# Layer 2 attention in row tiles: GpSimd alone norms the values, and the third quarter of the values is loaded and normed ahead of the keys

## The chip, the cores and the metric

The kernel runs on one core of a Trainium2 chip. The core has a matrix engine (PE, with PEld for its weight loads), a vector engine (DVE), a scalar engine (ACT), GpSimd (POOL) and a synchronising engine (SP), which here issues nearly all DMA transfers. The 16 DMA engines of the core move the data. The metric is the device time of one execution in microseconds, as the median of several. Smaller is better.

## The reference, cut to what matters

The program is a four-layer stack of cross attention and feed-forward blocks over 16 batches of 56 tokens with 128 features. The change touches only the attention of layer 2. For each batch:

```python
xn = _ln(x, ln1_s, ln1_b)
cn = _ln(context, lnc_s, lnc_b)            # context: 1500 rows of 128
q, (k, v) = xn @ Wq, split(cn @ Wkv)        # 16 heads of 64
k = concat(null_k, k); v = concat(null_v, v)   # 1501 keys
attn = softmax(where(mask, (q * scale) @ k.T, -max))
out = (attn @ v) @ Wo
return _ln(out, lno_s, lno_b)
```

The weights are folded (query times key weights, value times output weights), so the raw context, once normalised, serves as both keys and values. A value row is normalised as x * rstd - mean * rstd, which is one product and one addition with two scalars per row (tile VST holds them).

## The kernel before, in words

**Tiles.** The queries of a batch are 16 heads by 56 tokens = 896 rows, in 7 tiles of 128 rows (RT = 7), 112 tiles in all (TILES). The 1500 keys are 125 positions by 12 chunks (NCH = 12). The 125 positions are cut into four windows of 32, 32, 32 and 29 positions (WINDOWS = 4, LAST_KEYS = 29), so a window is a quarter of the values: 12 blocks of 32 (or 29) keys, 48 blocks in all. The tile V ("L2values") holds the values of one batch, with each block copied four times, once in each group of 32 partitions. There is one V and no second buffer.

**TensorE.** Step n of its loop runs scores(n), 4 products of 128x384 (line 1636), and then weigh(n - 8), one seventh of the product of probabilities and values (lines 1655): 7 blocks in four row tiles of the array, 56 matmul records, and 6 blocks (48 records) in the seventh step of a batch. Steps 0 to 6 of a batch read windows 0, 1, 1, 2, 2, 3, 3 for the last of their blocks. So window 2 is wanted first by step 3, and window 3 by step 5.

**Loads, on SP (lines 1550 to 1620).** load_values(b, w) overwrites a window of V. It waits until the last step of batch b - 1 that reads it is done (steps 1, 3, 5 and 6 for windows 0 to 3), and then issues four DMAs, one for each group of partitions: 32 rows of 6144 bytes for windows 0 to 2, 29 rows for window 3. In iteration b SP issues, in order: keys of b + 1 (after the last scores of batch b - 1), window 2 and window 3 of batch b - 1, window 0 of batch b, the moments of b + 2 (two broadcasts of 750 KB), window 1 of batch b, and the mask of b + 2 (after ACT has turned the mask of b + 1, which leaves its buffer free).

**Norms.** POOL norms the keys (lines 1721, 1723) and writes the null column (line 1728). The 12 blocks of each window are normed by three engines: 5 by POOL (line 1731), 3 by DVE (line 1858), 4 by ACT (line 1787). DVE and ACT do so at the end of the steps n that values_due names: windows 0 to 3 of batch b at n = 7b + 6, 7b + 8, 7b + 10 and 7b + 11, each behind a wait for the window's DMAs. Weigh waits for the three semaphores v_pool, v_act and v_dve. With the offset of 8 steps, window 1 is normed one step before weigh(b, 1) wants it, window 2 one step before weigh(b, 3), and window 3 two steps before weigh(b, 5).

**DVE and ACT in a step.** DVE: maximum(n) (line 1849), turn(n - 1) (the transpose, line 1866, which waits for weigh(n - 8)), invert(n) (line 1871). ACT: exp(n) (line 1776), scale(n) (line 1781), and once in a batch mask(b + 1) (lines 1801, 1804) and take_heads (line 1793).

Of the kernel before, what the change touches and what calls it, by code (L numbers as in the profile page):

```python
# [13 lines left out]
P = 128  # L14
# [1380 lines left out]
RT = 7  # L1395
# [7 lines left out]
WORK_COLUMNS = 2 * SM_COLUMNS + CELLS  # L1403
LAG = RT + 1
KEY_COLUMNS = S2 + 3
POOL_CHUNKS, DVE_CHUNKS, ACT_CHUNKS = range(5), range(5, 8), range(8, NCH)


class WideAhead:
# [63 lines left out]
def attention_16_wide_heads(nc, k, src, ahead):  # L1473
# [8 lines left out]
    with ExitStack() as ctx:  # L1482
# [1 line left out]
        PS = ctx.enter_context(nc.psum_tensor(name + "ps", [P, 8, BANK], F32))  # L1484
        s = semaphores(ctx, nc, name, LN_SEMS + " folded_q folded_q_ready folded_v folded_v_ready bias_filled bias_ready q_filled q_act q_dve "
                       "values_loaded0 values_loaded1 values_loaded2 values_loaded3 mask_loaded null_rows null_column constants margins mask_ready "
                       "v_zeroed stats_zeroed stats_spread offsets_ready v_pool v_act v_dve moments_filled moments_ready moments_stored slot_ready keys_loaded0 keys_loaded1 spread_loaded keys_moved keys_scaled "
                       "scores_filled max_done exp_done rinv_ready scaled turned pv_done heads_ready out_filled out_ready dve_chain")
        s2 = semaphores(ctx, nc, name + "o", LN_SEMS)
        values_loaded = (s.values_loaded0, s.values_loaded1, s.values_loaded2, s.values_loaded3)  # L1490
# [40 lines left out]
        def block_cells(a, b, block):  # L1531
# [2 lines left out]
            if b % 2 == 0:  # L1534
                return of.rearrange("p (g r t n) -> p g r t n", g=RT, r=RT, t=RT)[:, g, r]
            return of.rearrange("p (t r g n) -> p t r g n", t=RT, r=RT, g=RT)[:, :, r, g]

        def values_due(n):
            if n < WINDOWS:
                return [(0, n)]  # L1540
            b, t = divmod(n - RT - 6, RT)
            return [(b + 1, (0, 2, 4, 5).index(t))] if 0 <= b and b + 1 < B and t in (0, 2, 4, 5) else []

        def step_blocks(g):
            return range(RT * g, min(RT * g + RT, BLOCKS))
# [3 lines left out]
        @block.sync  # L1549
        def _(sp):  # L1550
            def load_values(b, w):
                if b:
                    last_step = (NCH * w + NCH - 1) // RT
                    sp.wait_ge(s.pv_done, RT * (b - 1) + last_step + 1)
                else:
                    sp.wait_ge(s.v_zeroed, 1)
                n = BW if w < WINDOWS - 1 else LAST_KEYS
                for a in range(4):
                    sp.dma_start(V[a * BW:a * BW + n, w * NCH:(w + 1) * NCH, :], src["ctx"][b][w * BW:w * BW + n]
                                 ).then_inc(values_loaded[w], 16)  # L1560

            def load_mask(b):
                if b:
                    sp.wait_ge(s.mask_ready, 2 * b)
                sp.dma_start(MR[:], src["mask_full"][b].partition_broadcast(P)).then_inc(s.mask_loaded, 16)

            def load_keys(b):
                if b < 2:
                    sp.wait_ge(s.slot_ready, 2 * b + 2)
                else:  # L1570
                    sp.wait_ge(s.scores_filled, RT * (b - 1))
                for rows in (slice(0, TT), slice(TT, P - 1)):
                    sp.dma_start(KT[rows, b % 2, 0:S2], src["ctxT"][b][rows]).then_inc(keys_loaded[b % 2], 16)

            def load_moments(b):
                if b == 1:
                    sp.wait_ge(s.q_filled, 2 * H)
                if b:
                    sp.wait_ge(s.keys_scaled, b)
                for x, to in enumerate((MEAN[:], scale_of(b))):  # L1580
                    sp.dma_start(to, scratch[x, b].rearrange("c n -> (c n)").partition_broadcast(P)).then_inc(s.spread_loaded, 16)

            load_mask(0)
            load_keys(0)
            sp.wait_ge(s.moments_ready, 1)
            sp.dma_start(scratch.rearrange("k (h b) c n -> (b c) (k h) n", h=2), MOMENTS).then_inc(s.moments_stored, 16)
            sp.wait_ge(ahead.s.means_ready, 1)
            sp.wait_ge(ahead.s.spread, B)
            sp.wait_ge(s.stats_zeroed, 1)
            sp.wait_ge(s.moments_stored, 16)  # L1590
            load_moments(0)
            for x, of in enumerate((ahead.means, rs)):
                for w in range(WINDOWS):
                    n = BW if w < WINDOWS - 1 else LAST_KEYS
                    for a in range(4):
                        sp.dma_start(VST[a * BW:a * BW + n, x, w], of[w * BW:w * BW + n]).then_inc(s.stats_spread, 16)
            load_values(0, 0)
            for a in range(4):
                at = a * BW + LAST_KEYS
                sp.dma_start(V[at:at + 1, BLOCKS - 1, :], k.ident[P - 1:P, :]).then_inc(s.null_rows, 16)  # L1600
            load_values(0, 1)
            load_keys(1)
            load_values(0, 2)
            load_values(0, 3)
            load_moments(1)
            load_mask(1)
            load_moments(2)
            load_mask(2)
            for b in range(1, B + 1):
                ahead_of = b + 2 < B  # L1610
                if b + 1 < B:
                    load_keys(b + 1)
                if b >= 2:
                    load_values(b - 1, 2)
                    load_values(b - 1, 3)
                if b < B:
                    load_values(b, 0)
                if ahead_of:
                    load_moments(b + 2)
                if b < B:  # L1620
                    load_values(b, 1)
                if ahead_of:
                    load_mask(b + 2)

        @block.tensor
        def _(pe):
# [12 lines left out]
            def weigh(step):  # L1639
                b, g = divmod(step, RT)  # L1640
                if g == 0:
                    pe.wait_ge(s.turned, RT * b + RT)
                    if b:
                        pe.wait_ge(s.heads_ready, 4 * b)
                    else:
                        pe.wait_ge(s.max_done, LAG)
                        pe.wait_ge(s.null_rows, 64)
                blocks = step_blocks(g)
                groups = WINDOWS * b + blocks[-1] // NCH + 1
                pe.wait_ge(s.v_pool, groups)  # L1650
                pe.wait_ge(s.v_act, groups)
                pe.wait_ge(s.v_dve, groups)
                for n in blocks:
                    for a in range(4):
                        last = nc.tensor.matmul(PS[:, 4 + a, 0:RT * BW], V[a * BW:(a + 1) * BW, n, :], block_cells(a, b, n),  # L1655
                                                start=n == 0, stop=n == BLOCKS - 1, tile_position=(a * BW, 0))
                last.then_inc(s.pv_done, 1)
# [56 lines left out]
        def _(pool):  # L1714
# [10 lines left out]
            def normalise_values(b, w):  # L1725
                pool.wait_ge(values_loaded[w], 64 * (b + 1))
                blocks = slice(w * NCH, (w + 1) * NCH)
                nc.gpsimd.tensor_copy(V[:, blocks, P - 1:P], NULL[:, blocks].unsqueeze(2))  # L1728
                for c in POOL_CHUNKS:
                    x = V[:, w * NCH + c, 0:P - 1]  # L1730
                    last = nc.gpsimd.tensor_scalar(x, x, VST[:, 1, w, b, c:c + 1], VST[:, 0, w, b, c:c + 1], ALU.mult, ALU.add)  # L1731
                last.then_inc(s.v_pool, 1)

            for u in range(2):
                nc.gpsimd.memset(KT[:, u, :], 0.0).then_inc(s.slot_ready, 1)
# [21 lines left out]
            normalise_values(0, 2)  # L1757
            normalise_values(0, 3)
            for b in range(1, B + 1):
                if b + 1 < B:  # L1760
                    normalise_keys(b + 1)
                if b >= 2:
                    normalise_values(b - 1, 2)
                    normalise_values(b - 1, 3)
                if b < B:
                    normalise_values(b, 0)
# [4 lines left out]
        def _(act):  # L1771
# [7 lines left out]
            def scale(m):  # L1779
                act.wait_ge(s.rinv_ready, m + 1)  # L1780
                nc.scalar.mul(SM[:, m % 2, 0:NPR], SM[:, m % 2, 0:NPR], rinv[:, m % 4:m % 4 + 1]).then_inc(s.scaled, 1)  # L1781

            def normalise_values(b, w):
                act.wait_ge(values_loaded[w], 64 * (b + 1))
                for c in ACT_CHUNKS:
                    x = V[:, w * NCH + c, 0:P - 1]
                    last = nc.scalar.activation(x, x, ACT.Identity, bias=VST[:, 0, w, b, c:c + 1], scale=VST[:, 1, w, b, c:c + 1])  # L1787
                last.then_inc(s.v_act, 1)

            def take_heads(b):  # L1790
                act.wait_ge(s.pv_done, RT * b + RT)
# [31 lines left out]
            for n in range(TILES + LAG):  # L1823
# [6 lines left out]
                    scale(n)  # L1830
                if t == (2 if b == 0 else 5) and b + 1 < B:
                    mask(b + 1)
                if n == 0:
                    act.wait_ge(s.offsets_ready, 1)
                for v in values_due(n):
                    normalise_values(*v)

        @block.vector
        def _(dve):
            link = Chain(dve, s.dve_chain)  # L1840

            def maximum(m):
# [3 lines left out]
                if m >= 2:  # L1846
# [3 lines left out]
                                               PS[:, bank:bank + 4, 0:NCH * BW],  # L1850
                                               MA[:, m // RT % 2].rearrange("p w c n -> p w (c n)"), 1.0, BIG[:],
                                               ALU.add, ALU.min, nmax[:, m % 4:m % 4 + 1]).then_inc(s.max_done, 1)

            def normalise_values(b, w):
                dve.wait_ge(values_loaded[w], 64 * (b + 1))
                for c in DVE_CHUNKS:
                    x = V[:, w * NCH + c, 0:P - 1]
                    last = nc.vector.tensor_scalar(x, x, VST[:, 1, w, b, c:c + 1], VST[:, 0, w, b, c:c + 1], ALU.mult, ALU.add)  # L1858
                last.then_inc(s.v_dve, 1)

            def turn(m):
                b, t = divmod(m, RT)
# [28 lines left out]
            for n in range(TILES + LAG):  # L1891
# [3 lines left out]
                    turn(n - 1)  # L1895
                if n < TILES:
                    invert(n)
                for v in values_due(n):
                    normalise_values(*v)
            for x in range(2):  # L1900
                dve.wait_ge(s.out_filled, x + 1)
                nc.vector.tensor_scalar(OUT[:, x * HALF:(x + 1) * HALF], PS[:, 4 + x, 0:HALF], OB[:], None, ALU.add
# [835 lines left out]
```

## Time and profile before

| | |
|---|---|
| median of 3 runs | 2301.94 us (2300.39 to 2303.09) |
| profiled execution, its time | 2306.95 us |
| profiled execution, span of the trace | 2305.2 us |
| busy in the span: PE, DVE, ACT, POOL | 87%, 64%, 59%, 39% |
| layer 2 attention, main loop | about 895 to 1730 us of the span |
| matmuls of scores and of weigh (L1636, L1655), busy | 347.9 and 346.8 us |

The trace is of the profiled execution, 1.75 us shorter than its time. It runs 5.0 us above the median of the other three. Times of rows are microseconds from the start of the span.

### The profile page before, as it was taken

The page shows a single profiled execution, that of the slowest core. Times are in us where ns is not written, and L with a number is a line of the kernel's source. Part 1 is how long each engine was busy: PE and PEld are TensorE (multiplying, and loading weights), DVE is VectorE, ACT ScalarE, POOL GpSimd, SP SyncE. Part 2 cuts the span into 40 slices and gives each one's busy share as a digit, 9 for nine tenths or more (in the row PEclk, how much of TensorE's full clock was granted, in tenths as well). Part 3 has the DMA queues.
Part 4 walks back from the last instruction along what each step waited for, and adds up shares of the span by engine and source line. Part 5 has one row for each costly group of instructions (what it writes and reads, how often), then busy time and mean ns, then how long its engine had stood idle before and what let it go on. Part 6 is the DMA issues. An engine that isn't in the chain of part 4 may idle for free. (4 is left out here: it accounts for less than half of the span.)

```text
span 2305.2 us, 52296 instructions
## 1 busy us (share of the span) xinstructions
PE 2006.2 (87%) x21121; PEld 1412.6 (61%) x21121; DVE 1470.6 (64%) x2958; ACT 1351.8 (59%) x2425; POOL 903.1 (39%) x728
## 2 busy tenths in 40 slices
PE   6999999768997997788888878887867889999997
PEld 3777777557885454456565655655664447777774
DVE  5677778679984453656555555655623667777784
ACT  5778777536763223666656566656630367777763
POOL 6655654037771931324222233332120054344310
PEclk7999999779998999899999999999988989999997
DMA  6445544224522123343344433433210155444420
GB/s 169 140 136 155 140 142 125 66 66 127 147 80 57 37 70 104 100 124 105 101 127 111 113 101 107 121 100 100 72 45 10 52 147 148 134 131 137 135 77 9
DMA packets 105519, 240.03 MB, mean 104 GB/s; under 512 B 45688, under 2 KB 54928, under 8 KB 105024
## 3 DMA queue, kind: packets, MB, share of 16 engines
q1 hardware_dynamic: 105280, 236.69, 36.8%
q8 instruction: 168, 2.75, 0.5%
q14 instruction: 71, 0.58, 0.1%
HBM read 155.38 MB, written 0.65 MB: 68 GB/s over the span
## 5 line engine op out<-in xcount | busy, mean ns | idle before, releaser
L1655 PE MATMUL L2ps<-L2work,L2values 32*128 32x224 f32 x6144 | 346.8, 375 | 86.9 <-ACT L2values L1787 64.7
L1636 PE MATMUL L2ps<-L2keys,L2qz 128*128 128x384 f32 x896 | 347.9, 532 | 64.8 <-DVE L2negmax L1849 64.8
L1655 PEld LDWEIGHTS L2ps<-L2work,L2values 32*128 32x128 f32 x6144 | 308.0, 198 | 151.0 <-issue 119.6
L1866 DVE STREAM_TRANSPOSE L2work<-L2work 128x1568 f32<-128x1568 f32 x112 | 202.8, 1811 | 187.5 <-PE L2ps L1655 186.7
L1636 PEld LDWEIGHTS L2ps<-L2keys,L2qz 128*128 128x128 f32 x896 | 170.1, 200 | 205.5 <-DVE L2negmax L1849 72.5
L1781 ACT ACTIVATE L2work<-L2work,L2rinv 128x1536 f32<-128x1536 f32 x112 | 176.6, 1577 | 188.2 <-DVE L2rinv L1871 188.2
L1849 DVE CUSTOM_DVE_ANT_0 L2work<-L2ps,L2maskadd,L2big 128x1536 f32<-128x1536 f32 x112 | 203.3, 1815 | 70.4 <-PE L2ps L1636 65.0
L654 ACT ACTIVATE L3probsT<-L3ps 128x448 f32<-128x448 f32 x384 | 196.1, 547 | 70.5 <-PE L3ps L511 65.9
L654 ACT ACTIVATE L0probsT<-L0ps 128x448 f32<-128x448 f32 x384 | 198.3, 552 | 47.9 <-PE L0ps L511 46.8
L1776 ACT ACTIVATE L2work<-L2work,L2negmax 128x1536 f32<-128x1536 f32 x112 | 175.6, 1568 | 69.6 <-DVE L2negmax L1849 69.6
L1728 POOL COPY L2values<-L2null_column 128x12 f32<-128x12 f32 x64 | 13.2, 206 | 475.9 <-DMA L2values<-in_ctx 459.7
L798 DVE TENSOR_REDUCE L0partmax<-L0ps 112x1 f32<-112x1000 f32 x128 | 153.4, 1199 | 58.8 <-PE L0ps L484 56.7
L798 DVE TENSOR_REDUCE L3partmax<-L3ps 112x1 f32<-112x1000 f32 x128 | 153.4, 1198 | 57.1 <-PE L3ps L484 55.0
L1731 POOL TENSOR_SCALAR L2values<-L2values,L2value_stats 128x127 f32<-128x127 f32 x320 | 146.8, 471 | 0.0
L511 PEld LDWEIGHTS L0ps<-L0query_stack,L0key_stack 99*128 99x128 bf16 x1536 | 110.6, 99 | 56.7 <-issue 13.6
L511 PEld LDWEIGHTS L3ps<-L3query_stack,L3key_stack 98*128 98x128 bf16 x1536 | 110.5, 99 | 55.0 <-issue 14.0
L1787 ACT ACTIVATE L2values<-L2values,L2value_stats 128x127 f32<-128x127 f32 x256 | 104.4, 479 | 61.0 <-DMA L2values<-in_ctx 61.0
L511 PE MATMUL L0ps<-L0query_stack,L0key_stack 99*128 99x112 bf16 x1536 | 133.9, 214 | 0.4 <-ACT L0probsT L654 0.4
L511 PE MATMUL L3ps<-L3query_stack,L3key_stack 98*128 98x112 bf16 x1536 | 133.3, 214 | 0.0
L605 POOL TENSOR_TENSOR L3keys<-L3keys,L3key_parts 128x1500 f32<-128x1500 f32 x16 | 48.6, 3037 | 193.0 <-ACT L3key_parts L701 193.0
L1858 DVE TENSOR_SCALAR L2values<-L2values,L2value_stats 128x127 f32<-128x127 f32 x192 | 58.7, 362 | 82.7 <-DMA L2values<-in_ctx 82.7
L793 DVE TENSOR_REDUCE L0partmax<-L0ps 112x1 f32<-112x500 f32 x128 | 86.2, 673 | 32.8 <-PE L0ps L476 32.8
(484 smaller groups left out, 4061.2 us busy)
## 6 DMA issues: line engine op xcount, KB each, us to landing
L2values<-in_ctx SPq DMA_DIRECT2D x192, 192.0 KB, 6.2
L0key_stack<-L0key_parts SPq DMA_DIRECT2D x192, 187.5 KB
L3key_stack<-L3key_parts SPq DMA_DIRECT2D x192, 187.5 KB
L0ctxT<-in_ctxT SPq DMA_DIRECT2D x16, 750.0 KB, 4.3
L1rawT<-in_ctxT SPq DMA_DIRECT2D x16, 750.0 KB, 6.6
L2mean_spread<-L_moments SPq DMA_DIRECT2D x16, 750.0 KB, 7.3
L3ctxT<-in_ctxT SPq DMA_DIRECT2D x16, 750.0 KB, 4.5
L2wqk<-L_moments SPq DMA_DIRECT2D x15, 750.0 KB, 24.3
```

The source lines that it names most:

```text
L511: last = nc.tensor.matmul(PS[:, bank, c * TT:(c + 1) * TT], KS[:, h % 4, tau, key_columns(4 * j + c)], QS[:, h % 4, tau, :], start=True, s ...
L654: ins = nc.scalar.activation(PT[:, h % 2, 4 * j:4 * j + 4, tau, :], PS[:, bank, 0:HALF].rearrange("p (c n) -> p c n", c=4), ACT.Exp)
L793: nc.vector.tensor_reduce(PM[:, h % 2, tau, 0:1], PS[0:TT, 0, 0:500], AX.X, ALU.max).then_inc(s.m0_done, 1)
L798: nc.vector.tensor_reduce(PM[:, h % 2, tau, 1:2], PS[0:TT, 1:3, 0:500], AX.XY, ALU.max).then_inc(s.m12_done, 1)
L1636: last = nc.tensor.matmul(PS[:, score_bank(m) + w, 0:NCH * BW], tile_rows(m), key_window(b, w), start=True, stop=True)
L1655: last = nc.tensor.matmul(PS[:, 4 + a, 0:RT * BW], V[a * BW:(a + 1) * BW, n, :], block_cells(a, b, n), start=n == 0, stop=n == BLOCKS - 1, ...
L1731: last = nc.gpsimd.tensor_scalar(x, x, VST[:, 1, w, b, c:c + 1], VST[:, 0, w, b, c:c + 1], ALU.mult, ALU.add)
L1776: nc.scalar.activation(SM[:, m % 2, 0:NPR], SM[:, m % 2, 0:NPR], ACT.Exp, bias=nmax[:, m % 4:m % 4 + 1], scale=-1.0, accum_out=ssum[:, m % ...
L1781: nc.scalar.mul(SM[:, m % 2, 0:NPR], SM[:, m % 2, 0:NPR], rinv[:, m % 4:m % 4 + 1]).then_inc(s.scaled, 1)
L1787: last = nc.scalar.activation(x, x, ACT.Identity, bias=VST[:, 0, w, b, c:c + 1], scale=VST[:, 1, w, b, c:c + 1])
L1849: nc.vector.tensor_tensor_reduce(SM[:, m % 2, 0:NPR].rearrange("p (w n) -> p w n", w=WINDOWS), PS[:, bank:bank + 4, 0:NCH * BW], MA[:, m / ...
L1866: nc.vector.transpose(turned_cells(b, t), SM[:, m % 2].rearrange("p (g r n) -> p g r n", g=RT, n=BW)).then_inc(s.turned, 1)
```

## The change

DVE and ACT norm no values any more: their normalise_values functions, values_due and the two calls in their loops go. POOL norms all 12 blocks of each window with the same instruction as before. Weigh waits for the one semaphore values_ready in place of three. On SP and on POOL, window 2 of batch b - 1 comes ahead of the keys of batch b + 1.

```diff
-POOL_CHUNKS, DVE_CHUNKS, ACT_CHUNKS = range(5), range(5, 8), range(8, NCH)
...
             for b in range(1, B + 1):
                 ahead_of = b + 2 < B
+                if b >= 2:
+                    load_values(b - 1, 2)
                 if b + 1 < B:
                     load_keys(b + 1)
                 if b >= 2:
-                    load_values(b - 1, 2)
                     load_values(b - 1, 3)
...
-                pe.wait_ge(s.v_pool, groups)
-                pe.wait_ge(s.v_act, groups)
-                pe.wait_ge(s.v_dve, groups)
+                pe.wait_ge(s.values_ready, groups)
...
-                for c in POOL_CHUNKS:
+                for c in range(NCH):
                     x = V[:, w * NCH + c, 0:P - 1]
                     last = nc.gpsimd.tensor_scalar(x, x, VST[:, 1, w, b, c:c + 1], VST[:, 0, w, b, c:c + 1], ALU.mult, ALU.add)
-                last.then_inc(s.v_pool, 1)
+                last.then_inc(s.values_ready, 1)
...
             for b in range(1, B + 1):
+                if b >= 2:
+                    normalise_values(b - 1, 2)
                 if b + 1 < B:
                     normalise_keys(b + 1)
                 if b >= 2:
-                    normalise_values(b - 1, 2)
                     normalise_values(b - 1, 3)
...
-            def normalise_values(b, w):
-                act.wait_ge(values_loaded[w], 64 * (b + 1))
-                for c in ACT_CHUNKS:
...
-            def normalise_values(b, w):
-                dve.wait_ge(values_loaded[w], 64 * (b + 1))
-                for c in DVE_CHUNKS:
...
-                for v in values_due(n):
-                    normalise_values(*v)
```

## Rows read from the trace of the kernel before

**Rows 1.** Groups by line, 880 to 1760 us (busy, mean ns, idle before).

```profile
L1731 POOL TENSOR_SCALAR L2values<-L2values,L2value_stats 128x127 f32<-128x127 f32 x320 | 146.8, 471 | 0.0
L1787 ACT ACTIVATE L2values<-L2values,L2value_stats 128x127 f32<-128x127 f32 x256 | 104.4, 479 | 61.0 <-DMA L2values<-in_ctx 61.0
...
L1721 POOL TENSOR_TENSOR L2keys<-L2keys,L2mean_spread 127x1500 f32<-127x1500 f32 x15 | 46.4, 3094 | 126.2 <-DMA L2keys<-in_ctxT 89.9 <-DMA L2wqk<-L_moments 36.3
```

**Rows 2.** Waits, 880 to 1760 us (total, times, longest).

```profile
POOL L2values L1728 <- DMA L2values<-in_ctx: 459.7, 32, 28.1
...
DVE L2values L1858 <- DMA L2values<-in_ctx: 82.7, 14, 25.0
...
PE L2ps L1655 <- ACT L2values L1787: 64.7, 27, 2.4
```

**Rows 3.** Timeline of PE, part of a batch (start, us, what, idle before).

```profile
1213.86 2.93 PE L1655 MATMUL L2ps<-L2work,L2values 32*128 32x224 f32 x56 [2.39 <-ACT L2values L1787]
...
1226.59 5.49 PE L1636 MATMUL L2ps<-L2keys,L2qz 128*128 128x384 f32 x8 [4.09 <-DVE L2negmax L1849]
1232.01 3.10 PE L1655 MATMUL L2ps<-L2work,L2values 32*128 32x224 f32 x56
1235.05 2.91 PE L1636 MATMUL L2ps<-L2keys,L2qz 128*128 128x384 f32 x8
1237.88 2.55 PE L1655 MATMUL L2ps<-L2work,L2values 32*128 32x224 f32 x48
```

**Rows 4.** Timeline of POOL: first instruction of a window, with its idle time.

```profile
1021.87 0.20 POOL L1728 COPY L2values<-L2null_column 128x12 f32<-128x12 f32 x1 [26.17 <-DMA L2values<-in_ctx]
...
1173.69 0.20 POOL L1728 COPY L2values<-L2null_column 128x12 f32<-128x12 f32 x1 [26.63 <-DMA L2values<-in_ctx]
...
1181.08 0.21 POOL L1728 COPY L2values<-L2null_column 128x12 f32<-128x12 f32 x1 [2.49 <-DMA L2values<-in_ctx]
...
1223.98 0.20 POOL L1728 COPY L2values<-L2null_column 128x12 f32<-128x12 f32 x1 [25.62 <-DMA L2values<-in_ctx]
...
1676.44 0.21 POOL L1728 COPY L2values<-L2null_column 128x12 f32<-128x12 f32 x1 [28.08 <-DMA L2values<-in_ctx]
...
1719.33 0.20 POOL L1728 COPY L2values<-L2null_column 128x12 f32<-128x12 f32 x1 [23.92 <-DMA L2values<-in_ctx]
```

**Rows 5.** Timeline of SP: mask, keys, and window 3 of the next batch.

```profile
1181.43 0.35 SPq L1565 DMA_DIRECT2D L2mask<-in_mask_full  x1
1181.82 0.91 SPq L1573 DMA_DIRECT2D L2keys<-in_ctxT  x2
...
1187.47 4.69 SPq L1559 DMA_DIRECT2D L2values<-in_ctx  x4
```

**Rows 6.** DMA issues, 880 to 1760 us (KB each, median us to landing).

```profile
L2values<-in_ctx SPq DMA_DIRECT2D x188, 192.0 KB, 6.2
...
L2values<-in_ctx SPq DMA_DIRECT2D x64, 174.0 KB
```

**Rows 7.** Stretches (engines' busy time, then PE clock, DMA share, GB/s).

```profile
990.00:994.00 4.00, 2.90 (x12) 1.40 (x8) 3.81 (x6) 2.68 (x5) 3.92 (x5) 1.00 0.06 26
...
1002.00:1006.00 4.00, 4.00 (x51) 2.86 (x44) 2.87 (x5) 1.71 (x3) 0.00 (x0) 1.00 0.99 297
```

**Rows 8.** Timeline of PE, start and end of the stage.

```profile
934.44 10.61 PE L1636 MATMUL L2ps<-L2keys,L2qz 128*128 128x384 f32 x24 [15.75 <-DVE L2negmax L1849]
...
1684.44 5.20 PE L1655 MATMUL L2ps<-L2work,L2values 32*128 32x224 f32 x104
...
1721.92 7.86 PE L1655 MATMUL L2ps<-L2work,L2values 32*128 32x224 f32 x104 [13.34 <-POOL L2values L1731]
```

**Rows 9.** Timeline of ACT: exp of tiles 3, 4 and 5.

```profile
929.86 1.56 ACT L1776 ACTIVATE L2work<-L2work,L2negmax 128x1536 f32<-128x1536 f32 x1
...
934.76 1.56 ACT L1776 ACTIVATE L2work<-L2work,L2negmax 128x1536 f32<-128x1536 f32 x1
...
938.43 1.58 ACT L1776 ACTIVATE L2work<-L2work,L2negmax 128x1536 f32<-128x1536 f32 x1 [0.20 <-DVE L2negmax L1849]
```

More of the change, by code:

```diff
@@ L1486, in attention_16_wide_heads @@
                        "values_loaded0 values_loaded1 values_loaded2 values_loaded3 mask_loaded null_rows null_column constants margins mask_ready "
-                       "v_zeroed stats_zeroed stats_spread offsets_ready v_pool v_act v_dve moments_filled moments_ready moments_stored slot_ready keys_loaded0 keys_loaded1 spread_loaded keys_moved keys_scaled "
+                       "v_zeroed stats_zeroed stats_spread offsets_ready values_ready moments_filled moments_ready moments_stored slot_ready keys_loaded0 keys_loaded1 spread_loaded keys_moved keys_scaled "
                        "scores_filled max_done exp_done rinv_ready scaled turned pv_done heads_ready out_filled out_ready dve_chain")
@@ L1536, in block_cells @@
             return of.rearrange("p (t r g n) -> p t r g n", t=RT, r=RT, g=RT)[:, :, r, g]
[L1538 to L1542, printed above, removed]
         def step_blocks(g):
@@ L1781, in scale @@
                 nc.scalar.mul(SM[:, m % 2, 0:NPR], SM[:, m % 2, 0:NPR], rinv[:, m % 4:m % 4 + 1]).then_inc(s.scaled, 1)
-            def normalise_values(b, w):
-                act.wait_ge(values_loaded[w], 64 * (b + 1))
-                for c in ACT_CHUNKS:
-                    x = V[:, w * NCH + c, 0:P - 1]
-                    last = nc.scalar.activation(x, x, ACT.Identity, bias=VST[:, 0, w, b, c:c + 1], scale=VST[:, 1, w, b, c:c + 1])
-                last.then_inc(s.v_act, 1)
             def take_heads(b):
@@ L1832, in _ @@
                     mask(b + 1)
-                if n == 0:
-                    act.wait_ge(s.offsets_ready, 1)
-                for v in values_due(n):
-                    normalise_values(*v)
         @block.vector
@@ L1852, in maximum @@
                                                ALU.add, ALU.min, nmax[:, m % 4:m % 4 + 1]).then_inc(s.max_done, 1)
-            def normalise_values(b, w):
-                dve.wait_ge(values_loaded[w], 64 * (b + 1))
-                for c in DVE_CHUNKS:
-                    x = V[:, w * NCH + c, 0:P - 1]
-                    last = nc.vector.tensor_scalar(x, x, VST[:, 1, w, b, c:c + 1], VST[:, 0, w, b, c:c + 1], ALU.mult, ALU.add)
-                last.then_inc(s.v_dve, 1)
             def turn(m):
@@ L1897, in _ @@
                     invert(n)
-                for v in values_due(n):
-                    normalise_values(*v)
             for x in range(2):
```

## The prediction, made before the changed kernel was run

> **What bounds the kernel now.** The page and the groups by line come first: only the layer 2 attention can move, so the rest of the argument stays between 880 and 1760 us. I read the waits of that stretch first. TensorE waits 64.7 us in 27 waits for ACT's share of the norms, but POOL waits 459.7 us and DVE 82.7 us for the transfers of the values themselves [rows 2]. That is the first thing to see: most of the waiting behind the norms is not for an engine that norms, but for data.
>
> The stretch that decides is window 3 of each batch. In the timeline of POOL its first instruction comes at 1173.69 and 1223.98, each after some 26 us of idleness, and 1021.87 to 1676.44 are thirteen such arrivals apart, 50.35 us each [rows 4]. Call the arrival L. SP issued the four transfers of the window that arrives at 1223.98 at 1187.47 [rows 5], so it took 36.5 us, where a window of 32 rows lands in 6.2 us [rows 6]. The windows of the trace say why: at 990 to 994 us the DMA share is 0.06, one sixteenth, at 26 GB/s, while in a burst it is 0.99 at 297 GB/s [rows 7]. So the 29-row transfers go one after another through a single DMA engine. Four times 174 KB [rows 6] at 26 GB/s is 27.4 us, and what is left of the 36.5 us is what lies ahead of them in that engine's queue and the bursts that slow it down. The shares of later transfers queue behind: window 1 of the next batch lands at 1181.08, 7.4 us after L, and the mask is issued at 1181.43 [rows 4, 5]. In a period of 50.4 us that DMA engine has only a pause of about 2 us (from 1181.1 to the first packet, some 1.7 us behind the issue at 1181.43 by my reading; the 1.7 cancels in what follows). TensorE needs less: its two matmul groups are busy 347.9 + 346.8 = 694.7 us in 16 batches, 43.4 us a batch, cold stretches included. **The loop is bound by one DMA engine, and by what gates its next work, not by the norms.**
>
> The Trainium skill has the rule for this ("DMA: Bandwidth & Descriptors", section "Why a DMA increments its semaphore by 16 and not by 1"): a transfer is spread over the largest number of engines up to 16 that divides its slowest dimension, and 29 rows leave one. By this rule, the trace agrees with its share of 0.06; the rule adds that 15 rows (the second part of the keys) use 15 engines, which no row here separates.
>
> **The change part by part.**
>
> *Norms leave ACT and DVE.* ACT loses 104.4 us of work and POOL gains 7 blocks a window, 448 more at 0.471 us or less [rows 1]. POOL then has 64 windows at 12 blocks. One window costs 0.2 us for the copy and 12 blocks at 0.45 (I take the first of them at the start of the next, a little under the mean of 0.471 [rows 1], which counts overlap), so 5.6 us. With four windows and two passes over the keys of 3.1 us each [rows 1] that makes 28.6 us of the 50 in a batch, so POOL doesn't become the bound. For windows 0, 1 and 2 the norm ends many microseconds before weigh asks for it, in place of one step before. TensorE's waits of 2.39 us behind ACT [rows 2, 3] and its wait behind DVE of 4.09 us [rows 3] are gone. They buy nothing: what TensorE saves early in the batch it spends waiting for window 3, whose loads start from the same gates.
>
> *The gate of the next round moves.* Count from L. Before, ACT norms, then does exp, scale and mask, and SP issues mask, keys and window 2 from L + 7.74 (1181.43) [rows 4, 5]; window 3 follows at L + 13.8 (1187.47), while that DMA engine is still busy with what was just issued. Now the mask no longer waits for L: ACT is through with it while TensorE waits for window 3, so mask is in the queue before L. But window 2 stands first in SP's order and waits for weigh(b, 5), and the keys, which could otherwise go ahead, are queued behind it on SP. Weigh(b, 5) starts at L + 5.65 (POOL alone, 5.6, and 0.05 for the semaphore) and takes 2.93 us warm [rows 3]: window 2 is issued at L + 8.7. The mask was part of what had to go first, 128 rows of 1500 bytes, some 0.5 us at burst rate with its start, so against before the single DMA engine resumes later by 8.7 - 7.74 - 0.5 = **+0.45 us a period** if the clock stays up.
>
> *It will not stay up.* TensorE now gathers its idle time in one piece: a period of some 53 us less 40 to 42 of work (seven steps of 2.93 and 2.83, and the cold stretch) is 11 to 12 us before weigh(b, 5). Rows after long waits: after 4.09 us eight scores matmuls take 5.49 in place of 2.91, a loss of 2.6 [rows 3]; after 15.75 us, 24 take 10.61 in place of 3 x 2.83 = 8.5, a loss of 2.1; after 13.34 us, 104 weigh matmuls take 7.86 in place of 5.20, a loss of 2.7 [rows 8]. The granted clock is 1.2 in place of 2.4 GHz for that time. I take 2.2 us, all of it inside weigh(b, 5), so window 2 is issued at L + 10.9 and a period grows by **2.65 us**. The bounds are 0 (then 0.45 a period) and 2.9 (weigh wholly at 1.2 GHz) plus 1 for the steps to window 3's gate, together 4.3. Weigh(b, 6) ends at 5.65 + 2.93 + 2.2 + 2.85 + 2.5 = L + 16.1, against L + 10.9 + 6 (1.5 MB of window 2 and keys, 5.1 us at 297 GB/s [rows 7], and some more outside the peak) for the queue, so the queue sets window 3's start, but only just.
>
> By the Trainium skill's rule ("TensorE: Matmul & The Clock Gate", section "What's actually happening") an idle TensorE falls back to 1.2 GHz and work that follows runs at that level at first; 2.9 us in place of my 2.2 in each period would be the sum by it, 8 us more in all.
>
> *Sum.* Twelve periods at 2.65 are 31.8. The next has no keys or moments in the queue and hangs on weigh(13, 6) alone: L + 16.1 against 13.8 before when the scores ahead of it ran warm [rows 4, 5], and up to 2.6 later when they ran cold [rows 3], so +1. From 1676.44 to 1719.33, weigh(14, 6) ends at 1689.64 (1684.44 + 5.20), L + 13.2 [rows 4, 8]; now L + 16.1, so +2.9. At the end weigh(15, 5) starts at 1721.92, 2.6 after 1719.33 [rows 4, 8]; now 5.65, so +3.1. At the start, where tile 3 waits for a mask as before, ACT and DVE lose their norms: exp of tile 3 comes 1.5 us earlier, and from it to tile 4's is 3.7 in place of 4.9 us (929.86 to 934.76, then 938.43) [rows 9]: -2.7. Together **+36 us**: 2306.95 + 36 = 2343 for the profiled execution. That execution is 5.0 above the median, so the median goes from 2301.94 to **2338 us**.
>
> **The rivals.**
>
> *The clock stays up* (weigh warm after the pause): 12 x 0.45 = 5.4, nearly nothing for the last two gates (L + 13.9 in place of 13.2 to 15), +3.1, -2.7: +6 us, 2308. All rows after waits beyond 4 us speak against it. 0.11, evenly on both sides of 0.2%.
>
> *TensorE's waits were the bound: faster.* If the slow landing of window 3 shrank, because its transfers were slow only for what TensorE and ACT did beside them, the period would fall to TensorE's 40 us or so: up to 13 x 10 = 130 us less, 2170. It decides once window 3 lands within about 25 us of its issue. The share of 0.06 in stretches with no other traffic speaks against it. 0.04. A milder case: the bursts fall differently on the single DMA engine's 27.4 us and spare 1 us or more in each period beyond the 2.65. 0.04, around 2290.
>
> *Window 2 ahead helps after all*: if that DMA engine didn't have a backlog when window 3 is issued, only weigh(b, 6) would count, L + 16.1 against 13.8 before, 2.3 a period: 2334, in the likeliest case's range.
>
> *POOL becomes the bound.* It would have to slow down from 0.45 to over 0.9 us a block beside DVE. Its mean of 0.471 was taken beside the same transposes [rows 1]. Slower by a further 3 us at each L would give 2338 + 45 = 2380. 0.05.
>
> *No difference that counts* (the later gate is absorbed by lighter contention): 0.06, 2302.
>
> **How the numbers follow.** The measurement tells a change from none at about 0.2%, 4.6 us. The likeliest case has 0.70 and reaches from 2320 (a loss of 1 us a period) to 2358 (4.3 a period). Faster by over 0.2%: 0.08. Within: 0.06 and half of the warm case, 0.12. Slower: 0.80. The range from 2308 to 2354 leaves out the faster cases, the unchanged one, the POOL case and the far end of the likeliest.
>
> **What would show it.** In the trace after: POOL's arrivals of window 3 some 53 us apart in place of 50.4; no wait of weigh for ACT or DVE; one idle stretch of TensorE of some 11 us a batch, ended by POOL's last norm of window 3; weigh(b, 5) at about 5 us; the issue of window 2 at L + 11, with the keys right behind, and the mask well before L; POOL busy with values for some 350 us in place of 146.8 [rows 1]. The prediction is wrong if the period is below 50 us, if window 3 lands much sooner than 35 us after its issue, or if weigh(b, 5) runs warm.

## The result, and the profile after

| | before | after |
|---|---|---|
| median | 2301.94 us (5 runs, 2300.39 to 2309.06) | 2317.64 us (5 runs, 2315.11 to 2322.28) |
| profiled execution, time and span | 2306.95, 2305.2 us | 2315.11, 2313.3 us |

The ratio is 1.0065, with a 95% interval of 1.0045 to 1.0085: some 15 us slower. The prediction had the sign and most of the mechanism, and 36 us for the size, more than twice what was measured.

The groups by line of the changed kernel, 880 to 1760 us, as on its page (busy, mean ns, idle before), show the work where it was meant to go:

```profile
L1647 PE MATMUL L2ps<-L2work,L2values 32*128 32x224 f32 x6144 | 353.8, 381 | 160.1 <-POOL L2values L1723 154.3
...
L1723 POOL TENSOR_SCALAR L2values<-L2values,L2value_stats 128x127 f32<-128x127 f32 x768 | 343.8, 474 | 0.0
```

Its waits in the same stretch (total, times, longest):

```profile
POOL L2values L1720 <- DMA L2values<-in_ctx: 373.8, 21, 27.5
...
PE L2ps L1647 <- POOL L2values L1723: 154.3, 15, 17.3
```

27 waits for ACT [rows 2] have become 15 for POOL, one in each batch but the first, and they are longer in all (154.3 us in place of 64.7). POOL is named because it came last, but in 21 waits POOL itself waited 373.8 us for the values. Its timeline gives the arrivals of window 3, L:

```profile
1017.73 0.20 POOL L1720 COPY L2values<-L2null_column 128x12 f32<-128x12 f32 x1 [23.54 <-DMA L2values<-in_ctx]
...
1173.66 0.20 POOL L1720 COPY L2values<-L2null_column 128x12 f32<-128x12 f32 x1 [23.32 <-DMA L2values<-in_ctx]
...
1225.30 0.20 POOL L1720 COPY L2values<-L2null_column 128x12 f32<-128x12 f32 x1 [23.58 <-DMA L2values<-in_ctx]
...
1585.79 0.20 POOL L1720 COPY L2values<-L2null_column 128x12 f32<-128x12 f32 x1 [21.75 <-DMA L2values<-in_ctx]
...
1684.88 0.20 POOL L1720 COPY L2values<-L2null_column 128x12 f32<-128x12 f32 x1 [27.50 <-DMA L2values<-in_ctx]
...
1727.49 0.20 POOL L1720 COPY L2values<-L2null_column 128x12 f32<-128x12 f32 x1 [20.61 <-DMA L2values<-in_ctx]
```

The first twelve arrivals are eleven full periods: (1585.79 - 1017.73) / 11 = 51.64 us. In the kernel before, the first is in [rows 4] and the twelfth is this row of the same view, so (1582.69 - 1021.87) / 11 = 50.98 us:

```profile
1582.69 0.21 POOL L1728 COPY L2values<-L2null_column 128x12 f32<-128x12 f32 x1 [26.87 <-DMA L2values<-in_ctx]
```

So a period grew by 0.66 us, where the sum had 2.65. (These are the periods of one execution of each kernel, 8.2 us apart in time; the medians are 15.7 us apart, so in a typical execution the growth may be somewhat more.) One of them on PE, to be read against [rows 3]:

```profile
1165.54 2.91 PE L1630 MATMUL L2ps<-L2keys,L2qz 128*128 128x384 f32 x8
1179.26 5.61 PE L1647 MATMUL L2ps<-L2work,L2values 32*128 32x224 f32 x56 [10.81 <-POOL L2values L1723]
1184.80 3.16 PE L1630 MATMUL L2ps<-L2keys,L2qz 128*128 128x384 f32 x8
1187.89 2.55 PE L1647 MATMUL L2ps<-L2work,L2values 32*128 32x224 f32 x48
```

and on SP, against [rows 5]:

```profile
1170.88 0.35 SPq L1558 DMA_DIRECT2D L2mask<-in_mask_full  x1
1184.92 1.70 SPq L1552 DMA_DIRECT2D L2values<-in_ctx  x4
1186.67 0.90 SPq L1566 DMA_DIRECT2D L2keys<-in_ctxT  x2
```

TensorE is idle once a batch, here for 10.81 us. Step 5 starts at L + 5.60 (1179.26) and runs cold, 5.61 us. Window 2 is issued at L + 11.26, with the keys right behind it, and the mask 2.8 us before L. This is one of the coldest batches. Over the eleven periods step 5 took 4.30 to 5.61 us, 4.87 on the mean, and window 2 was issued at L + 9.97 to L + 11.27, 10.54 on the mean. All this was forecast. What was not: from the issue of window 2 the next arrival is only 41.1 us off on the mean, where the sum had 42.1.

The batch that the prediction read in the kernel before was not a typical one either. There window 2 went out at L + 9.08, right behind the keys. So it did in four of the eleven periods; in the other seven it waited for step 5 and went out at L + 9.95 to L + 11.36, as here, where L is 1530.86:

```profile
1542.22 1.70 SPq L1559 DMA_DIRECT2D L2values<-in_ctx  x4
```

The mean of the eleven is L + 10.12. So the issue of window 2 itself came only 0.42 us later by the change (10.54), and the next arrival followed it by 41.1 us in place of 40.9. What lay ahead of window 2 in the kernel before, mask and keys from L + 7.74, is what the sum priced too low.

### The profile page after: what moved, and what is told of

It reads as the page before. It is cut to its first block and busy times, and to the rows that moved or that the text cites. A ratio compares the mean times of both kernels' runs of the same rounds, so it can differ in the third digit from the quotient of the medians.

```text
span 2313.3 us, 52183 instructions
## 1 busy us (share of the span) xinstructions
PE 1985.5 (86%) x21121; PEld 1406.5 (61%) x21121; DVE 1417.7 (61%) x2766; ACT 1256.2 (54%) x2169; POOL 1098.4 (47%) x1176
## 5 line engine op out<-in xcount | busy, mean ns | idle before, releaser
L1647 PE MATMUL L2ps<-L2work,L2values 32*128 32x224 f32 x6144 | 353.8, 381 | 160.1 <-POOL L2values L1723 154.3
L1647 PEld LDWEIGHTS L2ps<-L2work,L2values 32*128 32x128 f32 x6144 | 312.8, 202 | 223.5 <-POOL L2values L1723 163.5
L1630 PE MATMUL L2ps<-L2keys,L2qz 128*128 128x384 f32 x896 | 327.1, 507 | 20.4 <-DVE L2negmax L1831 20.4
L1723 POOL TENSOR_SCALAR L2values<-L2values,L2value_stats 128x127 f32<-128x127 f32 x768 | 343.8, 474 | 0.0
L1630 PEld LDWEIGHTS L2ps<-L2keys,L2qz 128*128 128x128 f32 x896 | 160.7, 189 | 150.8 <-issue 30.8
L1720 POOL COPY L2values<-L2null_column 128x12 f32<-128x12 f32 x64 | 13.6, 212 | 390.3 <-DMA L2values<-in_ctx 373.8
L605 POOL TENSOR_TENSOR L3keys<-L3keys,L3key_parts 128x1500 f32<-128x1500 f32 x16 | 48.6, 3036 | 192.5 <-ACT L3key_parts L701 192.5
L605 POOL TENSOR_TENSOR L0keys<-L0keys,L0key_parts 128x1500 f32<-128x1500 f32 x16 | 48.6, 3039 | 130.1 <-ACT L0key_parts L701 130.1
L793 DVE TENSOR_REDUCE L0partmax<-L0ps 112x1 f32<-112x500 f32 x128 | 86.2, 673 | 31.8 <-PE L0ps L476 31.8
L793 DVE TENSOR_REDUCE L3partmax<-L3ps 112x1 f32<-112x500 f32 x128 | 86.2, 673 | 29.8 <-PE L3ps L476 29.8
## 6 DMA issues: line engine op xcount, KB each, us to landing
L0key_stack<-L0key_parts SPq DMA_DIRECT2D x192, 187.5 KB
L3key_stack<-L3key_parts SPq DMA_DIRECT2D x192, 187.5 KB
```

Source lines behind the costliest of these rows:

```text
L605: nc.gpsimd.tensor_tensor(x, x, parts[:, 0], ALU.subtract).then_inc(s.parts_ready, 1)
L793: nc.vector.tensor_reduce(PM[:, h % 2, tau, 0:1], PS[0:TT, 0, 0:500], AX.X, ALU.max).then_inc(s.m0_done, 1)
L1630: last = nc.tensor.matmul(PS[:, score_bank(m) + w, 0:NCH * BW], tile_rows(m), key_window(b, w), start=True, stop=True)
```

## The experiments

Each kernel was timed against the kernel before in the same session. The ratios are to that kernel; the changed kernel's is 1.0065. Periods are means of the eleven full ones of one execution, read as above. None was taken twice, so a difference of 0.2 us says little.

| run | median us | ratio, interval | period us |
|---|---|---|---|
| changed, old order | 2313.60 | 1.0035 [1.0023, 1.0048] | 51.24 |
| before, new order | 2306.22 | 1.0006 [0.9993, 1.0019] | 51.03 |
| changed, 29 rows split | 2118.14 | 0.9187 [0.9167, 0.9207] | |
| changed, TensorE filled | 2297.67 | 0.9965 [0.9953, 0.9978] | 50.00 |
| before, 29 rows split | 2211.19 | 0.9598 [0.9571, 0.9624] | |
| before, no masks | 2290.83 | 0.9948 [0.9931, 0.9966] | 50.10 |
| changed, no masks | 2317.53 | 1.0061 [1.0039, 1.0083] | 51.45 |
| changed, DVE helps with window 3 | 2277.59 | 0.9889 [0.9867, 0.9911] | 48.52 |
| changed, mask in the burst | 2338.44 | 1.0136 [1.0111, 1.0162] | 53.22 |
| changed, split, old order | 2118.78 | 0.9184 [0.9162, 0.9207] | |

**The two halves of the change apart.** The changed kernel with the old order of SP and POOL:

```diff
-                if b >= 2:
-                    load_values(b - 1, 2)
                 if b + 1 < B:
                     load_keys(b + 1)
                 if b >= 2:
+                    load_values(b - 1, 2)
                     load_values(b - 1, 3)
```

> The changed kernel with the old order: keys ahead of window 2, on SP and POOL. My prediction held that the new order costs, because the keys' transfers wait on SP behind window 2's gate: without it keys and mask are queued before window 3 arrives (L), window 2 is issued at L + 11.3 as now, and the single DMA engine gets to window 3 at about L + 18.6 in place of 18.9, so some 0.3 us a period less and up to 1 us back for a burst that now falls on the tail of window 3: 2313 to 2325. Rival: the new order is what saved the 2 us a period that my prediction missed, because keys ahead of window 2 fill the DMA engines badly: then a period is about 2 us longer than in the changed kernel, 2340.

A ratio of 1.0035 and a period 0.40 us shorter than in the changed kernel: the new order costs a little, as the prediction had it (the two intervals, 1.0023 to 1.0048 and 1.0045 to 1.0085, just touch, so the amount is rough). The rival, with 2340 us, is out. The opposite, the kernel before with the new order alone:

> The kernel before with the new order alone (norms still on three engines). By my prediction's reasoning the keys are issued 1 to 2 us later behind window 2, and nothing is saved: 2302 to 2320. Rival (the order saves): window 2 and keys go through in 6.2 us in place of 9.8 for mask, keys and window 2, and the single DMA engine starts window 3 some 1 to 2 us sooner after L: 2280 to 2292.

No difference (1.0006; 51.03 against 50.98). So the order costs nothing that shows beside the three-engine norms and some 0.4 us a period beside POOL's, and the rest of the 0.66 belongs to the norms.

**The one DMA engine.** In both kernels:

```diff
                 for a in range(4):
-                    sp.dma_start(V[a * BW:a * BW + n, ...], src["ctx"][b][w * BW:w * BW + n])
+                    for lo, hi in ((0, BW),) if w < WINDOWS - 1 else ((0, 16), (16, LAST_KEYS)):
+                        sp.dma_start(V[a * BW + lo:a * BW + hi, ...], src["ctx"][b][w * BW + lo:w * BW + hi])
```

with waits of 128 in place of 64 for window 3. On the changed kernel:

> The changed kernel with each 29-row transfer of window 3 cut into 16 and 13 rows. If the one DMA engine that carries 29 rows is the bound, window 3 lands some 10 us after its issue, TensorE never waits for it, a batch takes TensorE's 39.6 us, and the stage ends some 185 us sooner: about 2130. If the 37 us came from contention or from the order of the queue and not from the split over engines, the time stays within 10 us of 2317.

It gives 2118 us, 8% under the kernel before and 8.6% under the changed one. Stretches of it (TensorE's busy time first, DMA share and GB/s last):

```profile
1200.00:1240.00 40.00, 40.00 (x442) 27.85 (x441) 25.88 (x30) 25.38 (x28) 27.71 (x54) 1.00 0.56 141
1240.00:1280.00 40.00, 40.00 (x446) 27.69 (x444) 25.78 (x28) 25.61 (x28) 28.77 (x54) 1.00 0.55 143
```

TensorE is busy without a gap and at 2.4 GHz, POOL 28 us in 40. The same bytes move, at some 142 GB/s in place of 109 in the eleven periods of the changed kernel. On the kernel before:

> The kernel before with each 29-row transfer of window 3 cut into 16 and 13 rows, as in the run on the changed kernel that gave 2118. With the one DMA engine relieved, what stays are TensorE's own waits behind ACT's norms, twice 2.4 us in a batch and some cold matmuls: a period of 44.5 to 46 us, 75 to 90 us less than now: 2210 to 2230, and then the change is worth 4 to 5% in such a kernel. Rival: the waits behind ACT only fill time that is lost anyway, and both split kernels come out within 1% of 2118.

It gives 2211 us. Its waits, 880 to 1660 us, keep the row of [rows 2] to the digit:

```profile
PE L2ps L1655 <- ACT L2values L1787: 64.7, 27, 2.4
```

So the whole change is worth 93 us (4.2%) in a kernel whose loads don't bind, and costs 15 us in this one. And once more with the old order:

> The changed kernel with window 3's transfers cut into 16 and 13 rows and the old order (keys ahead of window 2). With TensorE busy through the whole loop the order has nothing to decide: 2118 as with the new order, within 3 us. If keys ahead of window 2 delayed window 2 past its use, TensorE would wait again: 2125 or more.

2118.78 against 2118.14: with TensorE as the bound, the order decides nothing. So the 93 us belong to the norms, which without the new order cost some 8 us (1.0035) where the loads bind.

**The terms of a period.** The cold step 5:

```diff
+                if g == 5 and b and step + LAG < TILES:
+                    pe.wait_ge(s.max_done, step + LAG + 1)
+                    for _ in range(26):
+                        nc.tensor.matmul(PS[:, 0, 384:512], k.ident, k.ident, start=True, stop=True)
                 pe.wait_ge(s.values_ready, groups)
```

> The changed kernel with 26 extra matmuls on the identity, into columns of a scores bank that nothing reads, ahead of step 5 of batches 1 to 14: they add work of about 6 us where TensorE is idle and leave the results alone. If the cold step 5 (5.6 us in place of 2.9) sets the issue of the next window 2, window 2 goes out at L + 8.7 in place of 11.3 and a period is some 2.6 us shorter: about 2283. If the queue absorbs the later issue, the time stays at 2317. If the clock stays low all the same, 2317 too, but with step 5 still at 5.6 us.

```profile
1168.17 6.07 PE L1647 MATMUL L2ps<-const 128*128 128x128 f32 x52 [1.92 <-DVE L2negmax L1835]
1176.67 4.61 PE L1651 MATMUL L2ps<-L2work,L2values 32*128 32x224 f32 x56 [2.42 <-POOL L2values L1727]
```

In this batch the filler left 2.42 us of idleness, and step 5 was still partly cold, 4.61 us. So it was in three of the eleven periods. In the other eight it ran warm, as in the period with L = 1323.08:

```profile
1328.68 2.93 PE L1651 MATMUL L2ps<-L2work,L2values 32*128 32x224 f32 x56 [2.15 <-POOL L2values L1727]
```

The two kinds, side by side in one execution, are a clean measure of the term: with a warm step 5 window 2 was issued 1.4 to 1.7 us sooner and a period took 49.55 us on the mean, with a cold one 51.23. The delay passes into the period in full. What decides between the two kinds no run shows. The median fell by some 20 us. Work that computes nothing makes the kernel faster, so the clock term is real. The 2283 took the 5.61 us of the coldest batch for every batch, where the mean is 4.87, and all of them warm.

POOL's time alone for window 3. DVE takes blocks 5 to 11 of that window in the step where it waits for weigh of step 5 anyway:

```diff
+                if n >= RT + 6 and n % RT == 6:
+                    last_window(n // RT - 1)   # DVE: wait for window 3, norm blocks 5 to 11
                 if 0 < n <= TILES:
                     turn(n - 1)
```

> The changed kernel with 7 of the 12 blocks of window 3 normed by DVE, ahead of the transpose that waits for weigh of step 5 anyway. Step 5 then starts at L + 2.6 in place of 5.65, window 2 is issued 3 us sooner, and if this term of my sum holds as it stands a period is up to 3 us shorter, and the end 3 us sooner: 2280. If window 3 then waits for its own gate or for the burst ahead of it, part is lost: 2285 to 2300. Rival: POOL's longer norm costs nothing in the periods: 2314.

```profile
1170.54 0.20 POOL L1722 COPY L2values<-L2null_column 128x12 f32<-128x12 f32 x1 [22.25 <-DMA L2values<-in_ctx]
```

```profile
1173.25 4.86 PE L1649 MATMUL L2ps<-L2work,L2values 32*128 32x224 f32 x56 [7.05 <-POOL L2values L1725]
1178.04 2.92 PE L1630 MATMUL L2ps<-L2keys,L2qz 128*128 128x384 f32 x8
```

Step 5 starts at L + 2.71 in place of 5.60, and periods are 3.12 us shorter: this term, too, passes into the period in full. The kernel is 1.1% faster than the one before, and the best of those that leave the transfers as they are.

**The mask, the term that was mis-sized.** The masks of batches 3 to 15 not transferred, on the kernel before and on the changed one:

```diff
+                if b < 3:
                     sp.dma_start(MR[:], src["mask_full"][b].partition_broadcast(P)).then_inc(s.mask_loaded, 16)
...
-                act.wait_ge(s.mask_loaded, 16 * (b + 1))
+                act.wait_ge(s.mask_loaded, 16 * (min(b, 2) + 1))
```

> The kernel before, in which the masks of batches 3 to 15 are not transferred (the mask of batch 2 stays in its buffer; the waits of SP on mask_ready stay). Leaves out these 13 transfers. My prediction's sum took the mask for 0.5 us of what must go through before window 3: then 12 periods give 6 us, 2296 to 2300. Rival: the 1500-byte rows hold the single DMA engine for about 3 us, which is why 2 us a period of my sum were missing: 2265 to 2280.

> The changed kernel without the transfers of the masks of batches 3 to 15. Leaves out these 13 transfers. There the mask is queued before window 3 arrives and the DMA engines pause afterwards anyway, so nearly nothing: 0 to 0.7 us a period, 2309 to 2318, by both theories. If the mask cost 3 us in each period here too, 2280.

The mask costs the kernel before 0.88 us a period, and the changed kernel nothing that shows. The 2290.83 us of the first run lie between its two forecasts and meet neither; the second met its forecast. Stretches tell more. First the kernel before, whose window 3 came at 1173.69 (DMA share and GB/s last):

```profile
1183.00:1185.00 2.00, 2.00 (x10) 0.90 (x12) 1.83 (x5) 0.89 (x1) 0.52 (x2) 1.00 0.58 164
1185.00:1187.00 2.00, 2.00 (x44) 2.00 (x48) 1.82 (x2) 2.00 (x5) 0.00 (x0) 1.00 0.96 276
...
1189.00:1191.00 2.00, 2.00 (x20) 1.19 (x22) 1.11 (x3) 2.00 (x5) 0.96 (x1) 1.00 0.72 161
1191.00:1193.00 2.00, 2.00 (x48) 1.77 (x40) 1.13 (x2) 1.04 (x2) 1.92 (x2) 1.00 0.19 55
```

then the same kernel without masks, window 3 at 1173.98:

```profile
1183.00:1185.00 2.00, 2.00 (x28) 1.29 (x21) 0.89 (x1) 1.62 (x2) 0.81 (x2) 1.00 0.91 276
1185.00:1187.00 2.00, 2.00 (x10) 1.00 (x12) 1.77 (x6) 0.99 (x1) 0.00 (x0) 1.00 1.09 235
...
1189.00:1191.00 2.00, 2.00 (x14) 1.06 (x7) 1.57 (x1) 2.00 (x5) 1.92 (x2) 1.00 0.18 37
1191.00:1193.00 2.00, 2.00 (x24) 1.29 (x26) 1.11 (x3) 2.00 (x4) 2.00 (x1) 1.00 0.07 26
```

and the changed kernel, window 3 at 1173.66:

```profile
1183.00:1185.00 2.00, 2.00 (x21) 1.39 (x18) 0.00 (x0) 0.00 (x0) 2.00 (x6) 0.50 0.00 0
1185.00:1187.00 2.00, 2.00 (x6) 1.23 (x7) 1.86 (x2) 0.10 (x1) 2.00 (x5) 0.92 0.59 175
...
1191.00:1193.00 2.00, 2.00 (x7) 0.94 (x5) 1.44 (x2) 2.00 (x7) 2.00 (x6) 1.00 0.49 129
```

With the mask in front, the burst starts thin (0.58) and ends some 2 us later than without (0.72 against 0.18 at 1189 to 1191). The changed kernel's burst starts over 3 us later and ends at nearly the same time as that of the kernel before, about 1192.

The thin start is the mask's own. It isn't that window 2 came late: without masks window 2 went out later (L + 10.06 in place of 9.08), and the share at 1183 to 1185 is 0.91. In the changed kernel the mask can be seen by itself, beside window 3 alone, which moves 26 GB/s:

```profile
1171.86:1173.40 1.54, 0.00 (x0) 0.00 (x0) 0.00 (x0) 0.54 (x2) 0.00 (x0) 0.50 0.40 141
```

That leaves some 115 GB/s for the mask, so its 187.5 KB take about 1.6 us with the engines otherwise free, where the 297 GB/s of a burst would give 0.65.

Put back into the burst of the changed kernel, the mask should cost there what it cost in the kernel before:

```diff
                 if b >= 2:
+                    sp.wait_ge(s.pv_done, RT * (b - 2) + 6)
+                    if b + 1 < B:
+                        load_mask(b + 1)
                     load_values(b - 1, 2)
...
-                if ahead_of:
-                    load_mask(b + 2)
```

> The changed kernel with each mask from that of batch 3 on issued behind the gate of window 2 and directly ahead of it, where the kernel before had it in the burst (there ahead of the keys). Theory: a mask in that burst holds window 3 up by about 3 us a period, which the sum of my prediction took for 0.5; the periods grow from 51.6 to some 54.5 and the median to 2350 to 2358. By my prediction's 0.5 us: 2322 to 2326. Rival (the burst of keys, mask and window 2 was slow for another reason, as the spacing of the issues): 2318.

2338 us and 53.22 us a period: 1.6 us each, three times what the sum took and half of what the theory then said. Again the result lies between the forecasts. Here window 2 was issued 0.4 us behind the mask, and the burst is long all the same. The four kernels side by side, us from L, means of the eleven periods:

| kernel | burst starts | ends | lasts | its end to the next L | period |
|---|---|---|---|---|---|
| before | 8.63 | 17.58 | 8.95 | 33.40 | 50.98 |
| before, no masks | 8.46 | 15.43 | 6.96 | 34.67 | 50.10 |
| changed | 11.35 | 17.86 | 6.52 | 33.78 | 51.64 |
| changed, mask in the burst | 11.62 | 20.47 | 8.85 | 32.74 | 53.22 |

These are readings of the DMA share by tenths of a microsecond: a burst starts where it passes 0.1 after the pause and ends where it falls below 0.3 for good, each taken over three tenths. The end is a matter of where one cuts: at 0.2 the first and third last 9.22 and 6.61 us, at 0.5 they last 7.66 and 6.37, since with a mask the burst also thins out slowly.

## Why the prediction was wrong in size

1. *One DMA engine carries window 3 and bounds the loop.* Right. Shown by the split: 2317 to 2118 us with the same bytes.
2. *The norms' waits buy nothing here.* Right: TensorE's short waits are gone and the idle time is one piece a batch, 10.3 us on the mean of 15. With the load relieved the same change gains 4.2%.
3. *Step 5 starts at L + 5.65.* Right: 5.60, and the DVE run shows it passes into the period (3.12 us for 2.9).
4. *Cold by 2.2 us; window 2 issued at L + 10.9.* Nearly, on the mean: 1.9 (4.87 in place of 2.93) and L + 10.54. The filler run shows that such a delay passes into the period in full.
5. *A period grows by 8.7 - 7.74 - 0.5 plus the cold loss = 2.65.* **This step failed**, in the 0.5 us for what the mask had held up. The 7.74 is the issue of the mask. In the kernel before, a burst of mask, keys and window 2 began there, which lasted 8.95 us; the burst of window 2 and keys that took its place lasts 6.52. So 2.4 us came back, not 0.5 (1.3 to 2.6 by where one sets the end). The account by the table: the burst starts 2.72 us later (8.63, 11.35), is 2.43 shorter, and so ends 0.28 later; from its end to the next arrival it is 0.38 more; together 0.66. I had priced the mask by its bytes at the burst's peak rate, which is 0.65 us, and had rounded even that down. The mask lengthens a burst by 2.0 us in the kernel before (8.95 against 6.96) and by 2.3 in the changed one (8.85 against 6.52), so it is nearly all of the 2.4. Of such a lengthening only 0.88 and 1.58 us came through to the period. The 0.38 us is put down to nothing; no run isolates it. (I had also read 1.7 us from an issue to its first packet. It is about 1.0, and it cancels, as I had said.)
6. *The queue, not the gate of window 3, sets its start, but only just.* It fits. In the changed kernel window 3 is issued at L + 15.88 on the mean and its first packet would come about 1 us later, while the burst ends at L + 17.86. In the kernel before without masks the gate does bind: window 3 is issued at L + 14.93 on the mean, and the burst ahead of it ends at L + 15.43. For L = 1173.98 the issue is at 1189.36 and the first packet of the window at 1190.34, some 0.4 us after the last packet of the burst. This is one reason why a burst that ends 2.15 us sooner gave 0.88; how much of the other 1.3 us the gate took, no run isolates.
7. *The ends.* At the start -2.7 was forecast; the first arrival came 4.1 us sooner, 2.0 of which the stage already had when it began (its first norm at 883.15; 885.15 before), so -2.1. After the last arrival, weigh is through 13.3 us later (1740.83) in place of 10.5: +2.9 for my +3.1. The 14th gap was a mistake of its own: I counted a step of scores between weigh(14, 5) and weigh(14, 6), where there are no scores left; it changed by -0.3, not +2.9. The 13th took +3.8 for my +1, the 12th +1.5.

From its first norm to the end of weigh the stage took 857.7 us in place of 844.6: 11 x 0.66 = 7.3, the gaps and ends 5.8 more, together 13.1. The medians are 15.7 apart, the profiled executions 8.2. The prediction's 31.8 us for twelve periods were 8.8. The warm rival is out (step 5 took 4.30 us or more in every period). The mild rival, a burst that falls differently on the single engine, was nearest to the truth: I gave it 0.04 as a cause of a gain, and it took most of the forecast loss away. That 2317.64 us lies in the range from 2308 to 2354 is luck: the likeliest case reached down to 2320 only, and the part below was there for a clock that stays up, which it didn't.

## What to carry to other kernels

When waits for an engine end soon after its own wait for a transfer, look at the transfer first: a DMA share of 0.06 is one engine of sixteen, and four transfers of 29 rows, which all went through one engine, held this loop for 27 us of each 50. Cutting these four in two was worth 4% in the kernel before and 8.6% in the changed one; while they stayed on one engine, the best shift of work between engines was worth 1.1%. If something is moved out of a burst ahead of the bound, price it by how long the burst lasts with and without it, not by its bytes at the peak rate. And read issues and cold stretches over all periods before one batch stands for them: here they differ by over a microsecond from batch to batch, more than the effect in question. And give the resource that comes last before the gate (here window 3's norm) as many engines as stand idle there, even when one engine has the throughput for the whole.

## What the runs showed of the hardware that I had not expected

- A broadcast of 1500-byte rows, 187.5 KB, took about 1.6 us with the DMA engines otherwise nearly idle (some 115 GB/s, where large rows moved at 297). Ahead of 1.5 MB it lengthened the burst by 2.0 us in one kernel and 2.3 in another, and cost nothing that shows where the DMA engines paused anyway.
- 26 matmuls that compute nothing, in TensorE's idle time, made the kernel 0.9% faster than the changed one, because step 5 ran warm, in 2.93 us, in eight of eleven periods, where without them it took 4.30 to 5.61.
- POOL and DVE norming the same window at once (5 and 7 blocks) didn't hold each other up by much: five of POOL's took 2.48 us in place of 2.25 to 2.36 in the kernel before, seven of DVE's 1.88 us.
